# Opening of a Mamba layer kernel: loads in order of use, the first sequence's dt path by halves, the second sequence's convolution among the transposes

## The chip, the cores and the metric

The kernel runs on one core of a Trainium2 chip. The number that counts is the device time of one execution in microseconds (us), lower is better. The core has a matrix engine (TensorE, PE in the profile), a vector engine (VectorE, DVE), a scalar engine (ScalarE, ACT), a general engine (GpSimd, POOL), a queue that issues transfers (SyncE, SP) and 16 DMA engines.

## The reference

Eight sequences of 512 tokens with 128 features pass a Mamba layer; after it come attention and a mixture of experts, which the change doesn't touch. For each sequence the Mamba layer computes:

```python
xn = _layernorm(x, norm_w, norm_b)
x_ssm, z = jnp.split(xn @ W_in, 2, axis=-1)          # 256 channels each
xc = depthwise_conv(x_ssm, conv_w, taps=4) + conv_b
x_conv = _silu(xc)                                   # called u below
dt_low, B_mat, C_mat = jnp.split(x_conv @ W_x, [64, 80], axis=-1)
delta = jax.nn.softplus(dt_low @ W_dt + b_dt)
# for 16 states n, along the 512 tokens:
h = exp(delta * A[:, n]) * h + delta * B[n] * u
y = sum_n h * C[n] + u * D
out = x + (y * _silu(z)) @ W_out
```

## The kernel before

Channels or features lie on the 128 partitions and tokens along the free axis, so the 256 channels are two halves, h = 0 and 1, of 128 x 512 each. Every engine has its own instruction list, written out by hand, and the engines meet only at semaphores; each engine works its list in order, so an instruction that waits holds all that stands behind it.

**The loop over sequences.** `body(i)` runs the 16 states of sequence i. ACT writes `pA` = exp(delta * A) (function `state`, L501), half by half. VectorE runs the recurrence as a scan, `hb` <- `pA`, `bt` or `btp` (L700), half by half. The product delta * u * B is made on VectorE for nine states (`bt`, L688) and on GpSimd for seven (`btp`, L363). GpSimd multiplies by C (`hc`, L378), and PE adds the states up in `pY` (L821). A `pA` half is written only once the scan that read it is over. Between the states of body i stand the steps that prepare sequence i + 1: its convolution (`conv`, PE L778, on `xnT` and the tap weights `wtap`), `silu_in` (ACT L441, L442) and `silu_u` (VectorE L603), `x_proj` (PE L786), `low_copies` (ACT: `dtl` L454 and `rows` L456), `dt_proj` (PE L793), the softplus, and `dtu` = delta * u.

**The opening**, everything ahead of `body(0)`, which the change rewrites:
- SP loads half of x (sequences 0 to 3), eleven weight tensors, the other half of x, and then the attention weights. All eleven weights count on one semaphore, `s_w`. The tap values come through a buffer that is later called `yg`, so the row `yg<-in_L_attn_conv_w` is the load of the taps.
- VectorE computes the layer norm's statistics of a sequence in `token_stats` (`stats` L574, `mv` L578, `mean` and `ve` L580 and L581), and the four `wtap` products (L587). It normalises sequence 0 (`xn`, L591); GpSimd normalises sequences 1 to 7 (`rstd` L329, `xc` L338, `xn` L344).
- PE transposes `xn` into `pY` (L765), in one of two halves by turns, and ACT copies it to `xnT` with the norm's weight and bias (`tokens_in`, L434). A transpose into a half of `pY` waits for the copy out of it.
- For sequence 0 then come `conv`, `silu_in`, `silu_u`, `x_proj`, `low_copies`, `dt_proj`; ACT computes relu (L468), abs (L473) and exp (L475) of each half; then four squares of 128 x 1024 (L481). From these VectorE makes the polynomial of softplus in four steps (`dt_poly`, L624), `delta` (L628) and `dtu` (L615). ACT copies `dtu` to PSUM as `pU` (L462), VectorE makes the first `bt` (L688), and the first scan follows. Until the scans need it, `pA` is unused.

`conv(1, h)`, the second sequence's convolution, waits for `s_dl`, sequence 0's delta, because its output `pre` holds the softplus until then. PE has it at n = 1 and n = 2 of `body(0)`, but since PE has nothing else to do in the first states, it is in fact the first thing there.

## Time and profile before

| | |
|---|---|
| median of 3 runs | 809.0 us (808.64 to 810.63) |
| the profiled execution | 808.74 us |
| its span in the trace | 807.0 us |
| busy in the span: DVE, POOL, PE, ACT | 84%, 79%, 76%, 53% |
| sequence 0 prepared, up to VectorE's first product | 0 to 47.85 us |

A busy share is an average over stages with different limits. The opening is a stage where no engine is busy all the time; the Mamba loop lies from about 48 us to 528 us; attention and experts come after it.

### The profile page before, as it was taken

To read this page: it belongs to the slowest core of one execution; us is meant where nothing else is said; L and a number is where in the kernel's file an instruction comes from. 1 tells how busy PE (TensorE), PEld (TensorE's weight loads), DVE (VectorE), ACT (ScalarE), POOL (GpSimd) and SP (SyncE) were. 2 spreads that over 40 slices of the span, in tenths; PEclk is the share of its full clock that TensorE was granted. 3 is DMA by queue.
4 is the path that set the end of the run, shared out by engine and by line. 5 is a ranking of instruction groups with operands and counts; after the bars stand their busy time and mean duration, and the time that the engine had idled before them with its cause. 6 is when DMAs were issued, how large, how long until landed. Compare 5 with 4: busy or idle time off the path is not lost. (4 is left out here: it accounts for less than half of the span.)

```text
span 807.0 us, 12226 instructions
## 1 busy us (share of the span) xinstructions
PE 616.9 (76%) x2800; PEld 369.1 (46%) x2800; DVE 676.3 (84%) x1375; ACT 428.0 (53%) x910; POOL 641.2 (79%) x437
## 2 busy tenths in 40 slices
PE   2587788798698797798797767769989984399980
PEld 1232333432433432432442423247777774388980
DVE  4598999999999999999999999936888887177774
ACT  1657358367367458457457444325545450267761
POOL 2859999899899899899899899813566677148887
PEclk9979899899899899899899889989999995699995
DMA  6324444354254244354344343041222321767730
GB/s 185 123 115 160 156 155 148 119 169 157 107 169 159 104 169 159 106 167 159 117 156 159 127 155 122 13 79 54 74 67 82 111 94 46 242 207 233 246 133 22
DMA packets 60069, 107.44 MB, mean 133 GB/s; under 512 B 12824, under 2 KB 34534, under 8 KB 60018
## 3 DMA queue, kind: packets, MB, share of 16 engines
q1 hardware_dynamic: 56018, 98.63, 37.2%
q0 software_dynamic: 2784, 6.37, 2.3%
q10 hardware_dynamic: 1216, 1.87, 0.7%
q8 instruction: 20, 0.33, 0.2%
q14 instruction: 31, 0.25, 0.1%
HBM read 82.83 MB, written 11.57 MB: 117 GB/s over the span
## 5 line engine op out<-in xcount | busy, mean ns | idle before, releaser
L378 POOL TENSOR_TENSOR hc<-hb,cR 128x1024 f32<-128x1024 f32 x127 | 297.4, 2358 | 24.0 <-DVE hb L700 23.0
L821 PE MATMUL pY<-hc,ident 128*128 128x512 f32 x508 | 251.1, 628 | 50.9 <-POOL hc L378 38.7
L501 ACT ACTIVATE pA<-delta,aneg 128x512 f32 (+1 forms) x256 | 173.9, 689 | 169.5 <-DVE hb L700 164.8
L821 PEld LDWEIGHTS pY<-hc,ident 128*128 128x128 f32 x508 | 95.3, 197 | 199.2 <-issue 117.3
L700 DVE TENSOR_TENSOR_SCAN hb<-pA,bt 128x512 f32<-128x512 f32 x144 | 167.7, 1199 | 0.3 <-ACT pA L501 0.3
L700 DVE TENSOR_TENSOR_SCAN hb<-pA,btp 128x512 f32<-128x512 f32 x112 | 134.5, 1207 | 10.5 <-ACT pA L501 9.3
L363 POOL TENSOR_TENSOR btp<-dtu,bR 128x1024 f32<-128x1024 f32 x56 | 132.2, 2361 | 4.6 <-DVE dtu L615 4.6
L688 DVE TENSOR_TENSOR bt<-pU,bR 128x1024 f32<-128x1024 f32 x72 | 86.1, 1195 | 1.2 <-ACT pU L462 1.2
L778 PE MATMUL pre<-xnT,wtap 128*128 (+1 forms) x128 | 61.2, 625 | 3.2 <-DVE delta L628 2.1
L1307 ACT ACTIVATE a_pr<-a_pS,a_nmx 128x128 f32<-128x128 f32 x128 | 34.8, 383 | 33.8 <-DVE a_nmx L1402 33.8
L1842 ACT ACTIVATE m_hT<-m_pH,m_w1s 128x128 f32<-128x128 f32 x156 | 42.7, 381 | 12.2 <-PE m_pH L1881 12.0
L624 DVE SCALAR_TENSOR_TENSOR pre<-sq,pre 128x1024 f32<-128x1024 f32 x32 | 39.2, 1224 | 11.7 <-ACT sq L481 11.1
L1750 POOL DMA_INDIRECT out<-m_fo,m_orow x39 | 39.2, 1005 | 10.5 <-issue 9.9
L809 PE MATMUL pre<-xall,ident 128*128 (+1 forms) x60 | 17.8, 394 | 37.1 <-DVE delta L628 36.4
L778 PEld LDWEIGHTS pre<-xnT,wtap 128*128 128x128 f32 x128 | 25.5, 201 | 35.9 <-issue 35.9
L1891 PE MATMUL m_pO<-w,m_hT 128*128 x312 | 38.9, 278 | 3.5 <-ACT m_hT L1842 1.8
L1881 PE MATMUL m_pH<-m_yT,m_w1s 128*128 128x128 f32 x312 | 40.6, 286 | 0.0
L1245 POOL TENSOR_TENSOR a_rs<-a_ve,a_mhalf 128x2 f32<-128x2 f32 x16 | 11.5, 720 | 35.6 <-DVE a_ve L1435 35.6
L1881 PEld LDWEIGHTS m_pH<-m_yT,m_w1s 128*128 128x128 f32 x312 | 39.1, 204 | 0.0
L1273 POOL DMA_INDIRECT ysort<-a_yst,a_pidx x32 | 32.4, 1011 | 8.4 <-issue 8.1
L1891 PEld LDWEIGHTS m_pO<-w,m_hT 128*128 128x128 f32 x312 | 36.5, 192 | 4.8 <-issue 4.8
L1740 POOL TENSOR_TENSOR m_rs<-m_ve,m_mhalf 128x4 f32<-128x4 f32 x21 | 22.5, 1073 | 20.0 <-DVE m_ve L1778 19.7
(218 smaller groups left out, 1067.9 us busy)
## 6 DMA issues: line engine op xcount, KB each, us to landing
bR<-bc_rows SPq DMA_DIRECT2D x64, 512.0 KB, 4.7
cR<-bc_rows SPq DMA_DIRECT2D x64, 512.0 KB, 3.9
m_w1s<-w1x SPq DMA_DIRECT2D x35, 322.0 KB, 3.3
m_rows<-ysort SPq DMA_DIRECT2D x39, 130.0 KB, 2.9
x_grouped<-a_xg SPq DMA_DIRECT2D x64, 32.0 KB, 1.9
w1x<-in_L_ffn_W SPq DMA_DIRECT2D x8, 256.0 KB, 3.3
w<-in_L_ffn_W SPq DMA_DIRECT2D x8, 256.0 KB, 3.9
a_xg<-x_grouped SPq DMA_DIRECT2D x14, 128.0 KB, 2.1
```

What stands on the lines that cost most here:

```text
L363: nc.gpsimd.tensor_tensor(btp[:, k % 2], dtu[:], bR[:, n // 2 % RQ, n % 2].unsqueeze(1).to_broadcast([P, H, L]), ALU.mult).then_inc(s_pb, 1)
L378: nc.gpsimd.tensor_tensor(hc[:, n % HCB], hb[:, n % 4], cR[:, n // 2 % RQ, n % 2].unsqueeze(1).to_broadcast([P, H, L]), ALU.mult).then_inc ...
L501: nc.scalar.activation(pA[:, h], at(delta, i, off=h * L), ACT.Exp, scale=aneg[:, h, n:n + 1]).then_inc(s_a, 1)
L624: nc.vector.scalar_tensor_tensor(pre[:], sq[:, k], quad[k][1], pre[:], ALU.add, ALU.mult).then_inc(s_qa, 1)
L688: nc.vector.tensor_tensor(bt[:, k % BTB], pU[:], bR[:, n // 2 % RQ, n % 2].unsqueeze(1).to_broadcast([P, H, L]), ALU.mult).then_inc(s_db, 1)
L700: nc.vector.tensor_tensor_scan(hb[:, n % 4, h], pA[:, h], b_of[:, h], 0.0, ALU.mult, ALU.add).then_inc(s_h, 1)
L778: mm = nc.tensor.matmul(pre[:, h], wtap[:, k, h * P:(h + 1) * P], tokens(i, k), start=(k == 0), stop=(k == KC - 1))
L821: mm = nc.tensor.matmul(pY[:, h], ident[:], hc[:, n % HCB, h], start=(n == 0), stop=(n == N - 1))
L1750: nc.gpsimd.indirect_dma_start(out=out_rows, out_offset=bass.IndirectOffsetOnAxis(ap=orow[:, q, k:k + 1], axis=0), in_=fo[:, q, k], in_off ...
L1842: nc.scalar.activation(hT[:, n % 2, k, b], pH[n % 2][:, k, b * P:(b + 1) * P], ACT.Relu, bias=w1s[:, n % LQ, k, DF + b:DF + b + 1]).then_i ...
L1881: mm = nc.tensor.matmul(pH[n % 2][:, k, b * P:(b + 1) * P], w1s[:, n % LQ, k, b * P:(b + 1) * P], yT[:, n % 2, k], start=True, stop=True)
L1891: mm = nc.tensor.matmul(pO[n % 2][:, k * DM:(k + 1) * DM], hT[:, n % 2, k, b], w2[:, bass.ds(e, 1), b * DM:(b + 1) * DM].rearrange("p o d ...
```

## The change

**Loads.** x comes in three pieces: sequence 0, sequences 1 to 3, sequences 4 to 7, each with a semaphore of its own (`s_x[0]` to `s_x[2]`). The weights that the first convolution needs (norm weight and bias, `win`, `conv_b`, the taps) count on a new semaphore `s_wc`; the taps are loaded from ACT's queue. The six others count on `s_w`, with `wout` behind the last piece of x.

**Waits.** VectorE waits for `s_wc` ahead of the `wtap` products, makes two of them, normalises sequence 0, and makes the other two. ACT halves `conv_b` and the z half of `win` at once; it waits for `s_w` only behind the first `tokens_in`, and there come `aneg`, `dmat` and `ident2`, ahead of the first `silu_in`. VectorE's `token_stats(4)` lies between the two `silu_u` of sequence 0.

**dt path by halves, for sequence 0 alone.** `x_proj` takes each half as it comes and writes `pA`; `dt_proj` doesn't wait for the copy of `rows`. `first_exps` computes abs and exp of each half into `th`, so `pre` keeps its value; `first_squares` makes four squares of 128 x 512 for one half and relu behind them. `first_poly` makes polynomial, delta and `dtu` of one half and then of the other, through `pA`.

**Second convolution.** `conv(1, h)` waits only for relu of half h (`s_v`), and stands in PE's list between the transposes of sequences 4 to 7. ACT's last four `tokens_in` move into `body(0)`, two behind each of the states 0 and 1.

The core of the diff:

```diff
-                for q in range(XL):
-                    sp.dma_start(xall[:, q * NT // XL:(q + 1) * NT // XL, :],
...
+                load_x(sp, 0, 1, s_x[0])
+                sp.dma_start(nw[:], norm_w.rearrange("(p o) -> p o", o=1)).then_inc(s_wc, 16)
+                sp.dma_start(nb[:], norm_b.rearrange("(p o) -> p o", o=1)).then_inc(s_wc, 16)
+                sp.dma_start(win[:], W_in).then_inc(s_wc, 16)
+                sp.dma_start(cb[:], conv_b.rearrange("(h p) -> p h", p=P)).then_inc(s_wc, 16)
+                load_x(sp, 1, NS // 2, s_x[1])
...
+                load_x(sp, NS // 2, NS, s_x[2])
+                sp.dma_start(wout[:], W_out.rearrange("(h p) n -> p h n", p=P)).then_inc(s_w, 16)
...
         @block.scalar
+                nc.scalar.dma_start(taps, conv_w.rearrange("c o k -> o (c k)").broadcast_to([P, DI * KC])).then_inc(s_wc, 16)
             nc.scalar.preload_act_table_set("exp_and_others")
-            act.wait_ge(s_w, 16 * NWL)
-            nc.scalar.activation(aneg[:], alog[:], ACT.Exp).then_inc(s_an, 1)
...
+            act.wait_ge(s_wc, 16 * NWC)
+            nc.scalar.mul(cbh[:], cb[:], 0.5).then_inc(s_an, 1)
+            nc.scalar.mul(win[:, DI:2 * DI], win[:, DI:2 * DI], 0.5).then_inc(s_an, 1)
...
+            def first_exps(h):
+                act.wait_ge(s_dtp, h + 1)
+                nc.scalar.activation(th[:, h], pre[:, h], ACT.Abs, bias=bdt[:, h:h + 1]).then_inc(s_v, 1)
+                act.wait_ge(s_v, 2 * h + 1)
+                nc.scalar.activation(th[:, h], th[:, h], ACT.Exp, scale=-1.0).then_inc(s_v, 1)
+            def first_squares(h):
+                act.wait_ge(s_v, 4)
+                for k in range(4):
+                    nc.scalar.activation(sq[:, k, h], th[:, h], ACT.Square, bias=a_bias[k][:, 0:1]).then_inc(s_sq, 1)
+                nc.scalar.activation(rv[:, h], pre[:, h], ACT.Relu, bias=bdt[:, h:h + 1]).then_inc(s_v, 1)
...
             def body(i, first=False, last=False):
                 for n in range(N):
                     state(i, n)
+                    if first and n < 2:
+                        for k in range(2):
+                            tokens_in(NS // 2 + 2 * n + k, k)
...
             tokens_in(0, 0)
+            act.wait_ge(s_w, 16 * NWL)
+            nc.scalar.activation(aneg[:], alog[:], ACT.Exp).then_inc(s_an, 1)
...
+            def first_poly(h):
+                for k in range(4):
+                    dve.wait_ge(s_sq, 4 * h + k + 1)
+                    if k > 0:
+                        dve.wait_ge(s_qa, 5 * h + k)
+                    nc.vector.scalar_tensor_tensor(pA[:, h], sq[:, k, h], quad[k][1], th[:, h] if k == 0 else pA[:, h], ALU.add,
+                                                   ALU.mult).then_inc(s_qa, 1)
+                dve.wait_ge(s_qa, 5 * h + 4)
+                dve.wait_ge(s_v, 5 + h)
+                nc.vector.scalar_tensor_tensor(at(delta, 0, off=h * L), pA[:, h], lead, rv[:, h], ALU.mult,
+                                               ALU.add).then_inc(s_qa if h == 0 else s_dl, 1)
...
+                nc.vector.tensor_tensor(dtu[:, h], at(delta, 0, off=h * L), at(u, 0, off=h * L), ALU.mult).then_inc(s_du, 1)
...
                 if isinstance(i, int) and i == 1:
-                    pe.wait_ge(s_dl, 1)
+                    pe.wait_ge(s_v, 5 + h)
...
             transposes(3, 1)
-            with pe.Fori(2, NS // 2) as s2:
-                for k in range(2):
-                    transposes(2 * s2 + k, k)
+            transposes(4, 0)
+            conv(1, 0)
+            transposes(5, 1)
+            conv(1, 1)
+            transposes(6, 0)
+            transposes(7, 1)
```

**What moves on the engines.** SP's list, the loads at its start, before:

```order
L246 DMA xall<-in_L_attn_x 128x16x128
L249 DMA win<-in_L_attn_W_in 128x512
L250 DMA yg<-in_L_attn_conv_w 128x1024
L252 DMA nw<-in_L_attn_norm_w 128x1
L253 DMA nb<-in_L_attn_norm_b 128x1
L254 DMA cb<-in_L_attn_conv_b 128x2x1
L255 DMA wx<-in_L_attn_W_x 128x2x96
L256 DMA wdt<-in_L_attn_W_dt 64x256
L257 DMA bdt<-in_L_attn_b_dt 128x2x1
L258 DMA alog<-in_L_attn_A_log 128x2x16
L259 DMA dsk<-in_L_attn_D 128x2x1
L260 DMA wout<-in_L_attn_W_out 128x2x128
```

and the same stretch of SP's list now:

```order
L236 DMA xall<-in_L_attn_x 128x4x128
L251 DMA nw<-in_L_attn_norm_w 128x1
L252 DMA nb<-in_L_attn_norm_b 128x1
L253 DMA win<-in_L_attn_W_in 128x512
L254 DMA cb<-in_L_attn_conv_b 128x2x1
L236 DMA xall<-in_L_attn_x 128x12x128
L256 DMA wx<-in_L_attn_W_x 128x2x96
L257 DMA wdt<-in_L_attn_W_dt 64x256
L258 DMA bdt<-in_L_attn_b_dt 128x2x1
L259 DMA alog<-in_L_attn_A_log 128x2x16
L260 DMA dsk<-in_L_attn_D 128x2x1
L236 DMA xall<-in_L_attn_x 128x16x128
```

The first piece of x is a quarter of what it was, and the second half of x, which stood behind `wout`, now stands ahead of it.

ACT's list, from the copies behind `x_proj(0)` to state 2 of `body(0)`, as it is now (the exps of `state` are `pA<-delta,aneg`, the `tokens_in` are `xnT<-pY,nb,nw`):

```order
L498 ACTIVATE sq<-th,a_bias 128x512 x4
L499 ACTIVATE rv<-pre,bdt 128x512
L434 ACTIVATE xnT<-pY,nb,nw 128x512
L498 ACTIVATE sq<-th,a_bias 128x512 x4
L499 ACTIVATE rv<-pre,bdt 128x512
L434 ACTIVATE xnT<-pY,nb,nw 128x512
L466 COPY pU<-dtu 128x512 x2
L519 ACTIVATE pA<-delta,aneg 128x512 x2
L434 ACTIVATE xnT<-pY,nb,nw 128x512 x2
L519 ACTIVATE pA<-delta,aneg 128x512 x2
L434 ACTIVATE xnT<-pY,nb,nw 128x512 x2
L519 ACTIVATE pA<-delta,aneg 128x512 x2
```

Before, one row `sq<-pre,a_bias 128x1024 x4` stood for the squares, all `tokens_in` came ahead of the copy to `pU`, and the exps of states 0 to 2 stood together.

PE's list, from the second of sequence 0's projections to the first sum of states, now:

```order
L837 MATMUL pre<-dtl,wdt 128x512 x2
L803 MATMUL pY<-ident,xn 128x128 x8
L818 MATMUL pre<-xnT,wtap 128x512 x4
L803 MATMUL pY<-ident,xn 128x128 x4
L818 MATMUL pre<-xnT,wtap 128x512 x4
L803 MATMUL pY<-ident,xn 128x128 x8
L865 MATMUL pY<-hc,ident 128x512
```

Before, `pre<-xnT,wtap 128x512 x8` stood in one piece behind all the transposes; now each half of it (x4) has transposes behind it.

## Rows read from the trace of the kernel before

**Rows 1.** The page, costliest groups: busy us, mean ns, idle before, releaser.

```profile
L378 POOL TENSOR_TENSOR hc<-hb,cR 128x1024 f32<-128x1024 f32 x127 | 297.4, 2358 | 24.0 <-DVE hb L700 23.0
```

**Rows 2.** Busy time by stretch: start:end, length, PE, PEld, DVE, ACT, POOL, clock, DMA share, GB/s.

```profile
48.00:528.00 480.00, 384.21 (x938) 172.23 (x936) 458.00 (x482) 272.16 (x434) 449.14 (x209) 0.93 0.40 137
...
36.00:40.00 4.00, 0.15 (x1) 0.16 (x2) 0.93 (x1) 4.00 (x6) 3.01 (x3) 0.54 0.98 355
```

**Rows 3.** Timeline, sequence 0: start us, duration us, engine, line, work, [idle before, releaser].

```profile
7.24 0.87 DVE L574 BATCH_NORM_STATS2 stats<-xall 128x6 f32<-128x128 f32 x4 [6.20 <-DMA xall<-in_L_attn_x]
...
11.30 2.18 DVE L587 TENSOR_TENSOR wtap<-win,yg 128x256 f32<-128x256 f32 x4 [2.40 <-DMA wout<-in_L_attn_W_out]
...
13.40 1.10 DVE L591 TENSOR_SCALAR xn<-xall,mean,rstd 128x128 f32<-128x128 f32 x4
...
15.84 0.68 ACT L534 ACTIVATE dmat<-ident,dsk 128x128 f32<-128x128 f32 x2
...
16.08 8.68 PE L778 MATMUL pre<-xnT,wtap 128*128 128x512 f32 x16 [1.04 <-ACT xnT L434]
...
21.37 0.69 ACT L441 ACTIVATE th<-pre,cbh 128x512 f32<-128x512 f32 x1 [4.65 <-PE pre L778]
...
24.80 0.69 ACT L441 ACTIVATE th<-pre,cbh 128x512 f32<-128x512 f32 x1 [2.19 <-PE pre L778]
...
26.07 0.69 DVE L603 SCALAR_TENSOR_TENSOR u<-th,pre 128x512 f32<-128x512 f32 x1 [2.53 <-ACT pre L442]
```

**Rows 4.** The same timeline, from the first projection to the first product and beyond.

```profile
28.42 0.86 DVE L574 BATCH_NORM_STATS2 stats<-xall 128x6 f32<-128x128 f32 x4
...
28.81 0.58 ACT L454 COPY dtl<-pre 64x512 f32<-64x512 f32 x1 [2.07 <-PE pre L786]
...
30.45 0.86 DVE L574 BATCH_NORM_STATS2 stats<-xall 128x6 f32<-128x128 f32 x4
...
31.27 0.69 ACT L468 ACTIVATE rv<-pre,bdt 128x512 f32<-128x512 f32 x1 [0.47 <-PE pre L793]
...
34.91 4.13 ACT L481 ACTIVATE sq<-pre,a_bias 128x1024 f32<-128x1024 f32 x4
...
39.07 5.02 DVE L624 SCALAR_TENSOR_TENSOR pre<-sq,pre 128x1024 f32<-128x1024 f32 x4 [6.57 <-ACT sq L481]
...
44.13 1.22 DVE L628 SCALAR_TENSOR_TENSOR delta<-pre,rv 128x1024 f32<-128x1024 f32 x1
...
47.85 1.23 DVE L688 TENSOR_TENSOR bt<-pU,bR 128x1024 f32<-128x1024 f32 x1 [1.24 <-ACT pU L462]
```

**Rows 5.** Timeline, three issues; then the DMA view's issues with us to landing.

```profile
0.86 0.89 SPq L246 DMA_DIRECT2D xall<-in_L_attn_x  x1
...
3.60 0.43 SPq L250 DMA_DIRECT2D yg<-in_L_attn_conv_w  x1
...
8.94 0.75 SPq L246 DMA_DIRECT2D xall<-in_L_attn_x  x1
...
xall<-in_L_attn_x SPq DMA_DIRECT2D x1, 0.5 KB, 6.5
...
yg<-in_L_attn_conv_w SPq DMA_DIRECT2D x1, 512.0 KB, 5.4
```

**Rows 6.** Timeline, PE's weight loads within the first convolution.

```profile
17.92 0.34 PEld L778 LDWEIGHTS pre<-xnT,wtap 128*128 128x128 f32 x1 [0.52 <-issue]
...
20.31 0.19 PEld L778 LDWEIGHTS pre<-xnT,wtap 128*128 128x128 f32 x1 [0.24 <-issue]
```

**Rows 7.** Timeline, a pair of copies to xnT, and ACT and VectorE in `body(0)`.

```profile
38.91 1.47 ACT L434 ACTIVATE xnT<-pY,nb,nw 128x512 f32<-128x512 f32 x2
...
45.49 9.33 PE L778 MATMUL pre<-xnT,wtap 128*128 128x512 f32 x16 [2.13 <-DVE delta L628]
...
52.70 0.69 ACT L501 ACTIVATE pA<-delta,aneg 128x512 f32<-128x512 f32 x1 [1.56 <-DVE hb L700]
...
54.73 1.20 DVE L700 TENSOR_TENSOR_SCAN hb<-pA,btp 128x512 f32<-128x512 f32 x1
```

More of the change, by code:

```diff
@@ L144, in build_mamba @@
         s_w = sem("weights_loaded")
-        s_x = [sem(f"x_loaded{q}") for q in range(XL)]
+        s_x = [sem(f"x_loaded{q}") for q in range(3)]
+        s_wc = sem("conv_weights_loaded")
         s_id = sem("pool_consts")
@@ L227, in tile_out, with low_out @@
             return pre[:, 0, t * DM:(t + 1) * DM]
+        def low_out(i):
+            return pA if isinstance(i, int) and i == 0 else pre
         assert T == 4
@@ new lines, in _ @@
+                load_x(sp, 0, 1, s_x[0])
[4 more added lines that the diff above has]
+                load_x(sp, 1, NS // 2, s_x[1])
+                sp.dma_start(wx[:], W_x.rearrange("(h p) n -> p h n", p=P)).then_inc(s_w, 16)
@@ L535, in _ @@
             nc.scalar.mul(ident2[:], ident[:], 2.0).then_inc(s_dm, 1)
-            for m in range(2):
-                silu_in(0, m)
+            act.wait_ge(s_an, 4)
+            for h in range(H):
+                silu_in(0, h)
             tokens_in(1, 1)
             low_copies(0)
+            for h in range(H):
+                first_exps(h)
+            first_squares(0)
             tokens_in(2, 0)
-            for h in range(H):
-                dt_relu(0, h)
-                dt_exps(0, h)
-            for k in range(4):
-                dt_square(0, k)
+            first_squares(1)
             tokens_in(3, 1)
-            with act.Fori(2, NS // 2) as s2:
-                for k in range(2):
-                    tokens_in(2 * s2 + k, k)
             dtu_copy(0)
@@ L581, in token_stats, with taps_of @@
                 nc.vector.scalar_tensor_tensor(ve[:, bass.ds(s * T, T)], mv[:, :, 1], EPS, mv[:, :, 1], ALU.add, ALU.max).then_inc(s_ve, 1)
+            def taps_of(k):
+                nc.vector.tensor_tensor(wtap[:, k], win[:, 0:DI], taps.rearrange("p (c k) -> p c k", k=KC)[:, :, k],
+                                        ALU.mult).then_inc(s_prep, 1)
             dve.wait_ge(s_x[0], 16)
             token_stats(0)
-            dve.wait_ge(s_w, 16 * NWL)
-            for k in range(KC):
-                nc.vector.tensor_tensor(wtap[:, k], win[:, 0:DI], taps.rearrange("p (c k) -> p c k", k=KC)[:, :, k], ALU.mult).then_inc(s_prep, 1)
+            dve.wait_ge(s_wc, 16 * NWC)
+            for k in range(2):
+                taps_of(k)
             dve.wait_ge(s_rs, 1)
@@ L592, in _ @@
                                         ALU.mult).then_inc(s_xn, 1)
-            with dve.Fori(1, NS // XL) as s:
+            for k in range(2, KC):
+                taps_of(k)
+            dve.wait_ge(s_x[1], 16)
+            with dve.Fori(1, NS // 2) as s:
                 token_stats(s)
-            for q in range(1, XL):
-                dve.wait_ge(s_x[q], 16)
-            token_stats(NS // XL)
             def silu_u(i, h):
@@ L733, in _ @@
             silu_u(0, 0)
+            dve.wait_ge(s_x[2], 16)
+            token_stats(NS // 2)
             silu_u(0, 1)
-            for s in range(NS // XL + 1, NS - 1):
+            for s in range(NS // 2 + 1, NS):
                 token_stats(s)
-            token_stats(NS - 1)
-            for k in range(4):
-                dt_poly(0, k)
-            first_times_u()
+            for h in range(H):
+                first_poly(h)
             product(0, 0)
@@ L782, in x_proj @@
             def x_proj(i):
-                pe.wait_ge(s_us, 2 * i + 2)
                 for h in range(H):
-                    mm = nc.tensor.matmul(pre[0:R + 2 * N, 0], wx[:, h], at(u, i, off=h * L), start=(h == 0),
+                    if isinstance(i, int) and i == 0:
+                        pe.wait_ge(s_us, h + 1)
+                    elif h == 0:
+                        pe.wait_ge(s_us, 2 * i + 2)
+                    mm = nc.tensor.matmul(low_out(i)[0:R + 2 * N, 0], wx[:, h], at(u, i, off=h * L), start=(h == 0),
                                           stop=(h == H - 1))
@@ L843, in body @@
                             z_proj(i, h, last)
-                    if not last:
+                    if not last and not first:
                         for h in range(H):
@@ L847, in body @@
                                 conv(i + 1, h)
+                    if not last:
                         if n == X_PROJ_AT:
@@ L859, in _ @@
             transposes(1, 1)
+            pe.wait_ge(s_w, 16 * NWL)
             x_proj(0)
```

77 lines of the change are left out of this document (34 added, 43 removed).

## The prediction

> **What bounds the kernel now.** I looked first at the busy time by stretches: in the Mamba loop VectorE works 458 of 480 us [rows 2], while GpSimd, the next one, sits idle ahead of its largest group and waits there for VectorE's scans [rows 1]. So the loop runs at VectorE's pace, and what VectorE does in it isn't changed. Then the timeline of the opening. There nothing is full: VectorE waits for x, then for `wout`, the last of eleven weights, and from then on PE, ACT and VectorE hand sequence 0 to one another, until the first product starts at 47.85 us [rows 3, 4]. VectorE's work from there on is the same before and after, so each us by which that start moves should reach the end. The experts come last and use nothing of the opening. The profiled execution took 808.74 us against a median of 809.0; I subtract from 808.74, since the rows are its own.
>
> **Loads.** The transfers flow one behind the other. The second half of x lands at 8.94 + 6.5 = 15.4 us and `wout` ahead of it at 11.30, so 1 MB takes 4.1 us; the first half is used at 7.24, so its data flows from about 3.1 us, 2.2 us behind its issue at 0.86. The taps land at 3.60 + 5.4 = 9.0, so `win` and taps take 1.8 us together, and the nine other weights the 2.3 us to 11.3, some 0.26 each [rows 3, 5]. In the new order: a quarter of that half of x until 4.1; `win`, taps, two norm vectors and `conv_b` until 4.1 + 1.8 + 0.8 = **6.7**, when `s_wc` is complete; 768 KB of x until 9.8; five weights until 11.1; 1 MB of x until 15.2; `wout` and with it `s_w` at about **15.5**, 4.2 us later than before. The taps go out from ACT's queue; no row shows a load from there in the opening, so between 5.6 (they run beside the others, 1.1 us saved) and 6.7 (they share) I take 6.7: over the first 15 us the transfers run end to end by the rows above, and 1.1 us would be all that another queue could give. The Trainium skill says the same from the other side (DMA: Bandwidth & Descriptors, Issuing engines are not separate DMA queues): transfers from different engines interleave on the same 16 DMA engines and only issue time is saved. By that rule moving the taps is worth one issue on SP and no bandwidth; were it wrong, the first convolution would begin at 9.4 and not at 10.5.
>
> **The first convolution.** Two of the four `wtap` products take 2.18 / 2 = 1.1 us, so normalisation starts at 7.8 instead of 13.40. From there to the first matmul before was 16.08 - 13.40 = 2.7 us (transposes, copy to `xnT`), so it starts at **10.5**; the other two products lie beside the transposes. Its halves were done 5.3 and 8.7 us behind its start (21.37 and 24.80, when ACT takes them), so 15.8 and 19.2 now [rows 3]. But ACT now sits at its wait for `s_w`, with all of `silu_in` queued behind it, until 15.5; then `aneg`, `dmat` and `ident2` are five instructions of at most 128 columns. A `dmat` costs 0.34 [rows 3]; five at that price are 1.7 us, and as two have 32 columns I take 1.4. The first tanh starts at **16.9**, 1.1 us behind the matmuls. From tanh to the end of u are 26.76 - 24.80 = 2.0 us, so u of half 0 ends at 18.9; now `token_stats(4)` stands there, 30.45 - 28.42 = 2.0 us, and u of half 1, whose inputs are there at 20.5, runs from 20.9 to **21.6**. It ended at 26.76. Gain so far 5.2 us.
>
> **To the squares.** From u to the copy of `dtl` were 28.81 - 26.76 = 2.05 us with both halves of `x_proj`; half 0 is now done before, which takes off one matmul of two passes at 0.43, so 1.2: `dtl` at 22.8. From there to ACT's first use of `dt_proj` were 31.27 - 28.81 = 2.46, of which the copy of `rows` was 0.6 (the `dtl` copy took 0.58); without it 1.9: 24.7. ACT's six instructions took 34.91 - 31.27 = 3.64; the two relus now come later, and four take 2.5. Squares start at **27.2** instead of 34.91 [rows 4, 6]: 7.7 us gained.
>
> **The polynomial.** Before, it waited for all four squares (4.13 us). The first half square is ready at 27.8. VectorE has `token_stats` 5 to 7 ahead of it, 21.6 + 3 x 2.03 = 27.7: level. A step of 1024 columns took 5.02 / 4 = 1.26; a half step has no row, and lies between 0.63 (half of that) and the 0.69 of u, which has the same form; with its wait for the step ahead I take 0.70. Per half four steps, delta (0.70) and `dtu` (0.6) make 4.1, so both end at 36.0. ACT keeps ahead of it: squares of half 1 end at 27.2 + 2.3 + 0.6 + 0.75 + 2.3 = 33.2, and VectorE needs the last at 34.0. The copy to `pU` took 47.85 - 46.6 = 1.24 for two halves; one is left behind the end, 0.65. First product at **36.65**, 11.2 us earlier [rows 3, 4].
>
> **What is given back.** ACT's four late `tokens_in` stand between the exps. In the old time scale: the last exp of state 1 ends at 53.4, the pair of copies takes 1.47, the first exp of state 2 ends at 55.5, and VectorE would have begun that scan at 54.73 [rows 7]: **0.8 us** of VectorE's time. The first pair fits, since ACT had 1.5 us of room there. GpSimd's last normalisation ends about 39, later than `dtu` (36.0), but its first `hc` needs scans that end near 41.4. The loads of B and C rows follow `rows` as before and have 12 us where the product needs the first of them.
>
> **Sum:** 11.2 - 0.8 = 10.4 us, 808.7 - 10.4 = **798.3 us**.
>
> **PE's clock.** Within the first convolution the weight loads stand 0.86 us apart at 17.92 and 0.43 at 20.31: the level of 1.2 GHz and then that of 2.4 GHz, after PE had worked since 16.08 [rows 3, 6]. Between 36 and 40 us, when PE was all but idle, the granted clock was 0.54, close to 1.2 GHz [rows 2], and the second convolution took 9.33 instead of 16 x 0.43 = 6.9 us, so some 4.9 us of it ran slowly [rows 7]. The Trainium skill (TensorE: Matmul & The Clock Gate, What you observe) has it that an idle array falls to half rate and sustained activity releases it; by that rule the gap that the new order still has ahead of the transposes of sequence 4 makes `conv(1, 0)` start slowly, and the trace agrees. In numbers of the rows: PE is free from about 26 us until `tokens_in(2)` ends, 27.2 + 2.3 + 0.6 + 0.75 = 30.8. With 4.9 us at half rate and some 0.6 us for four transposes at full rate, `conv(1, 0)` ends at 37.2, transposes of sequence 5 at 37.8, `conv(1, 1)` at 41.2, transposes of sequence 6 at 41.8; ACT wants them at 53.4 - 11.2 = 42.2. That is met with 0.4 us to spare.
>
> **The rivals.**
> - *Half rate holds the second convolution.* `conv(1, h)` now stands in front of transposes that ACT needs inside `body(0)`, with the exps of state 2 behind them. If the clock stays at 1.2 GHz, each half takes 8 x 0.86 = 6.9 us and the transposes of sequence 6 are done at 47.9, 5.7 us late: 799 to 804.0. For it: 0.4 us of room; against it: the rise seen before. Chance 0.13.
> - *The weights come late.* `s_w` now ends with 1 MB of x ahead of it, and behind ACT's wait is everything. Each us later is a us lost; if that piece took twice its 4.1 us, 802.4. Against it: the same piece had landed at 15.4. Chance 0.12.
> - *More is gained.* No stall at state 2, `s_w` before 14.5, taps beside the rest: 798.3 - 0.8 - 0.5 - 1.1 = 795.9; half steps at 0.63 would give 0.7 more, 795.2. Chance 0.10.
> - *Nothing arrives.* GpSimd or a later stage sets the end: 808.7. Against it rows 1 and 2. Chance 0.03.
> - *Slower.* PE's work now comes in shorter bursts, and if the clock stayed at 1.2 GHz through the whole opening, the first convolution costs 16 x 0.86 - 8.7 = 5.1 us more, one matmul each of the two projections 1.8 in all, and the second convolution 5.7: 12.6 against the 10.4 gained, 811.0, and every us of half rate in the loop adds to it, since PE's 384 of 480 us at a clock of 0.93 [rows 2] would be 714 at 0.5. It takes all of these; with the first convolution at its old speed it isn't slower. Chance 0.02.
> - *The forecast*, 796.3 to 800.3 by its own terms (stats, clock, half steps). Chance 0.60.
>
> **How the numbers follow.** A measurement here tells 0.3%, 2.4 us, from no change. Slower comes from its rival and a share of "nothing arrives": 0.03; same 0.03; faster 0.94. The range runs from the lower bound of the gaining case, 795, to 803, which holds the late weights and over half of the held convolution; about 0.15 is left out.
>
> **What the profile of the changed kernel would show.** First matmul at 10.5; ACT's first tanh released by a DMA and the `aneg` group, not by PE, at 16.9; squares at 27.2; first product at 36.65; a gap of 0.8 us ahead of the first `btp` scan, put down to ACT; weight loads of `conv(1, 0)` 0.86 us apart for about five passes. If the first matmul is in time and the first product isn't, the halves are at fault; if both are and the end isn't, VectorE doesn't set the pace.

## The result

The changed kernel takes **805.0 us** (median; 804.7 to 806.79, 6 runs); the kernel before took 809.94 us beside it (808.64 to 811.23, 6 runs). The ratio is 0.9944, with a 95% interval of 0.9929 to 0.9958: faster by 0.4 to 0.7%, some 4.9 us, where 10.4 us were forecast. 805.0 lies above the range of 795 to 803. The profiled execution spans 803.0 us against 807.0 before.

What answers in it to [rows 3] is this timeline of the opening up to the first convolution and the first half of u:

```profile
0.80 0.46 SPq L236 DMA_DIRECT2D xall<-in_L_attn_x  x1
...
6.29 0.87 DVE L596 BATCH_NORM_STATS2 stats<-xall 128x6 f32<-128x128 f32 x4 [5.26 <-DMA xall<-in_L_attn_x]
...
7.88 1.14 DVE L606 TENSOR_TENSOR wtap<-win,yg 128x256 f32<-128x256 f32 x2
...
8.04 1.36 POOL L332 TENSOR_TENSOR rstd<-ve,mhalf 128x4 f32<-128x4 f32 x1 [6.41 <-DVE ve L603]
...
9.44 1.11 DVE L617 TENSOR_SCALAR xn<-xall,mean,rstd 128x128 f32<-128x128 f32 x4 [0.42 <-POOL rstd L332]
...
12.04 1.22 PE L818 MATMUL pre<-xnT,wtap 128*128 128x512 f32 x1 [0.96 <-ACT xnT L434]
...
17.14 0.29 ACT L560 ACTIVATE ident<-ident 128x128 f32<-128x128 f32 x1
...
17.39 0.69 ACT L441 ACTIVATE th<-pre,cbh 128x512 f32<-128x512 f32 x1
...
20.76 0.69 ACT L441 ACTIVATE th<-pre,cbh 128x512 f32<-128x512 f32 x1 [2.13 <-PE pre L818]
...
22.04 0.69 DVE L629 SCALAR_TENSOR_TENSOR u<-th,pre 128x512 f32<-128x512 f32 x1 [1.11 <-ACT pre L442]
```

The reader is to see that the statistics wait until 6.29 us for a piece of x issued at 0.80, and that the path to u runs through the second half of the convolution: the second tanh waits 2.13 us for PE.

The same timeline from the squares on, in answer to [rows 4]:

```profile
28.32 2.56 ACT L498 ACTIVATE sq<-th,a_bias 128x512 f32<-128x512 f32 x4
...
28.75 1.04 POOL L347 TENSOR_TENSOR xn<-xc,rstd 128x512 f32<-128x512 f32 x1 [0.26 <-POOL xc L341]
29.08 1.26 DVE L658 SCALAR_TENSOR_TENSOR pA<-sq,th 128x512 f32<-128x512 f32 x1 [0.50 <-ACT sq L498]
...
30.45 2.30 DVE L658 SCALAR_TENSOR_TENSOR pA<-sq,pA 128x512 f32<-128x512 f32 x3
...
32.78 0.69 DVE L662 SCALAR_TENSOR_TENSOR delta<-pA,rv 128x512 f32<-128x512 f32 x1
...
33.48 1.04 POOL L347 TENSOR_TENSOR xn<-xc,rstd 128x512 f32<-128x512 f32 x1 [1.28 <-PE pY L803]
33.51 1.56 DVE L668 TENSOR_TENSOR dtu<-delta,u 128x512 f32<-128x512 f32 x1
...
38.60 1.04 POOL L347 TENSOR_TENSOR xn<-xc,rstd 128x512 f32<-128x512 f32 x1 [1.66 <-PE pY L803]
...
38.84 1.34 DVE L668 TENSOR_TENSOR dtu<-delta,u 128x512 f32<-128x512 f32 x1
...
40.91 1.22 DVE L726 TENSOR_TENSOR bt<-pU,bR 128x1024 f32<-128x1024 f32 x1 [0.73 <-ACT pU L466]
...
48.50 1.22 DVE L738 TENSOR_TENSOR_SCAN hb<-pA,btp 128x512 f32<-128x512 f32 x1 [0.63 <-ACT pA L519]
```

Three VectorE instructions of 128 x 512, worth 0.69 us each, take 1.26, 1.56 and 1.34, and each of them overlaps a GpSimd `xn` (the normalised tokens of a later sequence). The first product starts 6.9 us earlier than in [rows 4], not 11.2. With the stall at state 2 (VectorE idle for 0.63 us, the product to that scan 0.7 us longer than before), 6.2 are left at the first `btp` scan [rows 7].

From there I followed the lead, that is how much earlier the same work stands than in the kernel before, on to the end. The last scan starts at 514.08 instead of 519.93 us: 5.9. The end comes 4.0 earlier. The loss lies in the attention: from the first maximum of its scores (532.37; before 538.78) to the experts (681.94; before 685.95) it takes 149.57 us instead of 147.17. The largest piece is the last sixteen products of v with the probabilities, before and after:

```profile
668.39 1.97 PE L1561 MATMUL a_pO<-a_v,a_prT 128*128 128x33 f32 x16
```

```profile
662.91 3.60 PE L1610 MATMUL a_pO<-a_v,a_prT 128*128 128x33 f32 x16
```

They run at the two levels of PE's clock, 2.4 and 1.2 GHz (a granted clock of 1.00 and 0.50), as busy time in windows shows (start:end, length, PE, clock, DMA share, GB/s), before and after:

```profile
665.00:670.00 5.00, 4.65 (x36) 0.72 0.15 53
```

```profile
660.00:665.00 5.00, 4.65 (x27) 0.50 0.15 53
```

The granted clock fell to half at 664.4 us before, came back from 667.8 to 671.2 and stayed at half until 701.9; after, it stayed at half from 656.9 to 697.9. In the 5 us stretch of the fall (660 to 665 us before, 655 to 660 after) PE was busy for 3.17 us before and 3.33 after.

### The profile page after: what moved, and what is told of

Read it like the earlier page. It is cut to its first block and busy times, and to the rows that moved or that the text cites. A ratio compares the mean times of both kernels' runs of the same rounds, so it can differ in the third digit from the quotient of the medians.

```text
span 803.0 us, 12234 instructions
## 1 busy us (share of the span) xinstructions
PE 620.6 (77%) x2800; PEld 371.5 (46%) x2800; DVE 679.1 (85%) x1381; ACT 428.6 (53%) x914; POOL 642.0 (80%) x437
## 5 line engine op out<-in xcount | busy, mean ns | idle before, releaser
L865 PE MATMUL pY<-hc,ident 128*128 128x512 f32 x508 | 253.7, 634 | 51.3 <-POOL hc L381 40.6
L1891 ACT ACTIVATE m_hT<-m_pH,m_w1s 128x128 f32<-128x128 f32 x156 | 42.6, 384 | 10.7 <-PE m_pH L1930 10.6
L644 DVE SCALAR_TENSOR_TENSOR pre<-sq,pre 128x1024 f32<-128x1024 f32 x28 | 34.2, 1223 | 5.0 <-ACT sq L485 4.6
```

The costliest lines, as they stand in the source:

```text
L865: mm = nc.tensor.matmul(pY[:, h], ident[:], hc[:, n % HCB, h], start=(n == 0), stop=(n == N - 1))
L1891: nc.scalar.activation(hT[:, n % 2, k, b], pH[n % 2][:, k, b * P:(b + 1) * P], ACT.Relu, bias=w1s[:, n % LQ, k, DF + b:DF + b + 1]).then_i ...
```

## The experiments

Each median was taken beside the kernel before on the same chip, and the ratio in brackets is to it: 808.35 us for `pool_held`, `loads_only`, `no_interleave` and `taps_sp`; 809.03 for `after_again`, `dtu_from_psum`, `tokens_gap` and `best`; 810.15 for the four kernels profiled again; 810.25 for the three `held` and `wout_early`; 809.07 for the last two.

All start times below are of one profiled execution, and the same kernel's opening moves by itself: the first product started at 40.91, 41.14 and 39.68 us in three executions of the changed kernel, and at 47.85 and 49.31 in two of the kernel before. So a start that differs by less than 1.5 us says nothing alone; the durations of single instructions, and what they wait for, do.

**1. GpSimd held back.** The theory: a VectorE instruction with both operands in SBUF waits for the GpSimd instruction that is running.

```diff
-            with pool.Fori(1, NS // 2) as s2:
+            with pool.Fori(1, NS // 2 - 1) as s2:
...
+            pool.wait_ge(s_du, 2)
+            for k in range(2):
+                normalise(NS - 2 + k, k)
```

> The changed kernel, in which GpSimd waits for both halves of dtu before it normalises sequences 6 and 7; the work is the same. Theory: VectorE's dtu steps, which read both operands from SBUF, took 1.56 and 1.34 us because GpSimd was normalising at the same time; with GpSimd idle there they take 0.6 each, and the first product starts 1.7 us earlier, at 39.2 instead of 40.9. Only the product's start is the test: the two late normalisations hold ACT's copies in the loop, so the whole may be 5 to 8 us longer. Rival: a 128x512 dtu simply costs 1.4 us as a half step (its wait for delta included); then the steps and the start at 40.9 stay.

The timeline of VectorE, with the one GpSimd instruction left beside it:

```profile
28.87 1.04 POOL L347 TENSOR_TENSOR xn<-xc,rstd 128x512 f32<-128x512 f32 x1 [0.26 <-POOL xc L341]
...
29.29 1.17 DVE L661 SCALAR_TENSOR_TENSOR pA<-sq,th 128x512 f32<-128x512 f32 x1 [0.59 <-ACT sq L501]
...
33.63 0.69 DVE L671 TENSOR_TENSOR dtu<-delta,u 128x512 f32<-128x512 f32 x1
...
34.24 0.69 DVE L661 SCALAR_TENSOR_TENSOR pA<-sq,th 128x512 f32<-128x512 f32 x1
...
38.09 0.69 DVE L671 TENSOR_TENSOR dtu<-delta,u 128x512 f32<-128x512 f32 x1
```

Both `dtu` and the second `sq` with `th` take 0.69, and the product starts at 39.50. The two `dtu` alone would not prove it: in `after_again` and `after_look`, the changed kernel as it is, GpSimd's `xn` started behind the first `dtu` and not ahead of it, both `dtu` took 0.69, and the second `sq` with `th` took 1.53 in their place. Of the 15 profiles with the path by halves, `pool_held` is the only one in which none of these three is late. In all 15 together 20 instructions with both operands in SBUF are late, and each ends 0.55 or 0.56 us behind the end of the GpSimd instruction that it overlaps (`xn`, once `xc`), whenever it had started: a wait, and not a slower pace.

The stall at state 2 grew to 1.22 us, now put down to GpSimd, and the last scan started at 512.83 us. The median is 806.72 us (0.9969; 0.9952 to 0.9986), no better than the changed kernel's; its attention took 150.67 us.

**2. The operand in PSUM.** Delta of sequence 0 stays in `pA`, ACT copies it to SBUF behind it, and `dtu` reads `pA` and u.

```diff
+                nc.vector.tensor_tensor(dtu[:, h], pA[:, h], at(u, 0, off=h * L), ALU.mult).then_inc(s_du, 1)
```

> The changed kernel, in which delta of sequence 0 is written to PSUM (pA), dtu reads it there, and ACT copies it to SBUF behind the copy to pU: no dtu step has both operands in SBUF. GpSimd is left as it is. Theory (GpSimd holds VectorE off only where both operands come from SBUF): both dtu steps take 0.7 us while GpSimd works, and the first product starts 1.6 us earlier, at 39.3; total 1.5 us below the changed kernel. Rival (any VectorE work is slowed by a working GpSimd): dtu stays at 1.3 to 1.6 us and so does the rest.

```profile
33.33 0.69 DVE L666 TENSOR_TENSOR dtu<-pA,u 128x512 f32<-128x512 f32 x1
...
33.86 1.04 POOL L347 TENSOR_TENSOR xn<-xc,rstd 128x512 f32<-128x512 f32 x1 [1.84 <-PE pY L801]
...
33.94 1.52 DVE L660 SCALAR_TENSOR_TENSOR pA<-sq,th 128x512 f32<-128x512 f32 x1
...
38.62 0.69 DVE L666 TENSOR_TENSOR dtu<-pA,u 128x512 f32<-128x512 f32 x1
```

Both `dtu` take 0.69, but here no `xn` was running when they started, and `after_look` shows the same pattern without this edit: this run doesn't tell the operand from the moment. The wait stands at the next instruction with both operands in SBUF, `sq` and `th`: 1.52. Product at 40.04; 805.58 us (0.9948; 0.9929 to 0.9966).

`best` (experiment 7), which has the same edit, does tell them apart:

```profile
30.81 1.04 POOL L348 TENSOR_TENSOR xn<-xc,rstd 128x512 f32<-128x512 f32 x1 [0.27 <-PE pY L801]
30.85 0.69 DVE L666 TENSOR_TENSOR dtu<-pA,u 128x512 f32<-128x512 f32 x1
31.46 0.94 DVE L660 SCALAR_TENSOR_TENSOR pA<-sq,th 128x512 f32<-128x512 f32 x1
```

Its `dtu` starts 0.04 us behind an `xn` and takes 0.69; in the changed kernel one started 0.03 behind an `xn`, with both operands in SBUF, and took 1.56. The next one here, `sq` with `th`, waits again. GpSimd waits too when it comes second: in `wout_early` two `xn` start 0.13 and 0.03 us behind a `dtu` and take 1.46 and 1.56 us instead of 1.04.

**3. The parts alone.** `loads_only` is the kernel before with the first part of the change; `no_interleave` is the changed kernel without the third (`conv(1, h)` and the late tokens where they were).

> The kernel before with the first part of the change alone: loads in order of use, the taps from ACT's queue, the waits for them, two wtap products ahead of the normalisation, statistics in the new order. Theory: all the gain up to u of half 1 comes from here, so the first matmul starts at 12.0 (before 16.1) and u ends at 22.7; then the whole dt path runs as before, and the first product starts at 43.8, 4.0 us earlier than in the kernel before. Total 4 us under the kernel before if nothing is lost later. Rival: the polynomial of the kernel before waits for work that the loads don't move (the transposes and normalisations of sequences 4 to 7); then the first product stays near 46.

> The changed kernel without its third part: the second convolution is back in body 0 and waits for delta, and ACT's copies to xnT of sequences 4 to 7 are again ahead of the copy to pU. Theory: the third part is worth little or nothing by itself, since it costs 0.7 us at state 2; but ahead of the copy to pU the last copy to xnT needs GpSimd's last normalisation, which ends near 39 to 40, and the transposes, so ACT copies dtu only at about 42 and the first product starts at about 42.3 instead of 40.9: total 0.7 us above the changed kernel. Rival: the copies fit into ACT's idle 3.9 us, the product starts at 40.9 or before and the total is 0.7 us below the changed kernel.

`loads_only`: first matmul at 12.08, u done at 23.50, product at 44.64, last scan 517.25, 804.94 us (0.9949; 0.9932 to 0.9966). That is nearly half of the product's gain (3.2 of 6.9 us) and, within the intervals, all of the kernel's. `no_interleave`: product at 41.73, where ACT's tokens hold the copy to `pU`, so that the product comes 2.54 us behind `dtu` and not 0.73; last scan 513.52, 805.81 us (0.9963; 0.9947 to 0.9978). The third part takes 1.8 us off that wait, but it brings the stall, and nothing of it is seen at the last scan.

**4. The taps.** One line moved from ACT's queue to SP's, behind `win`.

> The changed kernel with the taps loaded from SP's queue behind win, as before, and not from ACT's. Theory: the taps, issued at the same time as the first piece of x, share the DMA engines with it, so that x landed at 6.29 instead of 4.1; behind win they let x go first. The first statistics then start at about 4.5 and not at 6.3; the last of the five loads still lands at about 7.8, so the wtap products don't move and the first matmul comes only 0.4 us earlier (11.6), without the wait for rstd. Rival: the small piece of x is slow by itself (512-byte rows); then the statistics stay at 6.3 and the first matmul comes at 12.0 or later.

```profile
3.50 0.87 DVE L595 BATCH_NORM_STATS2 stats<-xall 128x6 f32<-128x128 f32 x4 [2.46 <-DMA xall<-in_L_attn_x]
...
6.89 1.14 DVE L605 TENSOR_TENSOR wtap<-win,yg 128x256 f32<-128x256 f32 x2 [1.72 <-DMA cb<-in_L_attn_conv_b]
...
10.54 2.07 PE L817 MATMUL pre<-xnT,wtap 128*128 128x512 f32 x2 [0.95 <-ACT xnT L433]
```

x of sequence 0 is used at 3.50 instead of 6.29 us, the taps' products start 1.0 us sooner, the first matmul 1.5 sooner, at the 10.5 us forecast. But u of half 1 ended only 0.3 us sooner (22.38), since PE's granted clock rose 5.5 us behind the first matmul here, and 3.1 us behind it in the changed kernel. 803.35 us (0.9928; 0.9906 to 0.9949).

**5. The gate on the late weights**, that is ACT's wait for `s_w` ahead of the first tanh. `wout` is issued ahead of the last piece of x.

> The changed kernel with one edit: the load of the output weights is issued ahead of the last piece of x instead of behind it, so that the semaphore of the late weights, which gates ScalarE ahead of the first tanh, is complete some 3 to 4 us sooner. Theory of the trace: in the changed kernel the first tanh waited for its matmul and the products u for their tanh, so the gate did not bind. First tanh, u, squares, first product and median all as in the changed kernel (17.4, 22.7, 28.3 and 40.9 us, within 0.5 us where the clock rises at the same place; 805.0 to 805.6 us). Rival, the prediction's (the gate binds as soon as the loads are in order of use): first tanh 1 us or more earlier, product at 39.5 us or earlier, median 804 us or less.

ACT's prologue ends at 13.1 instead of 17.4 us; the first tanh starts at 17.36 (17.39), the second at 20.73 (20.76), u ends at 22.69 (22.72). 805.09 us (0.9935; 0.992 to 0.9949). The gate cost nothing. (The product came at 40.04, because VectorE's steps were less in GpSimd's way.)

**6. The stall at state 2.** Tokens of sequences 4 and 5 between the two copies to `pU`, those of 6 and 7 behind state 0.

> The changed kernel with ACT's copies to xnT of sequences 4 and 5 between the two copies to pU, where ACT was idle for 3.9 us, and those of sequences 6 and 7 behind state 0; nothing behind state 1. Theory: the 0.6 us by which VectorE waited ahead of the first btp scan comes from the pair of copies behind state 1; it goes to 0, the distance from first product to that scan falls from 7.6 to 6.9 us, total 0.7 us lower. Rival: the transposes of sequences 6 and 7 are late and hold ACT behind state 0 instead; then the first scan of state 1 waits for it and nothing is gained.

The stall is gone (first product to first `btp` scan 6.89 us, 7.59 in the changed kernel), but the copy to `pU` waits behind the tokens, and the product comes 1.58 us behind `dtu` and not 0.73: product at 42.09, last scan 513.79, 805.61 us (0.9953; 0.9935 to 0.9971). The 0.7 us went from one wait to another. For scale, the changed kernel unchanged, beside it:

> The changed kernel once more, unchanged, as the reference for the three beside it. Theory: from the last scan to the end of attention its profile lost 1.9 us against the kernel before, because PE's granted clock fell to half earlier there (656.9 against 664.4); where the clock falls within the attention varies from one execution to the next, so this execution may show the fall later, and then 287 us from last scan to end as in the kernel before. Rival: the loss is fixed to the earlier start; then the stretch is 289 us again. The opening should repeat within 0.3 us: first product at 40.9.

It gave 805.3 us (0.9953; 0.9935 to 0.997), product at 41.14, last scan 513.73, attention 149.50.

**7. Together.** `best`: taps behind `win` on SP, `xn` ahead of all four `wtap` products, `wout` ahead of the last piece of x, delta through PSUM, tokens as in 6.

> The changed kernel with everything that the runs so far point to: taps from SP's queue behind win, normalisation of sequence 0 ahead of all four wtap products, wout ahead of the last piece of x, delta of sequence 0 through PSUM, copies to xnT in ACT's gap. Theory: first matmul at 8.9 (12.0 in the changed kernel), u of half 1 ends at 19.6 (22.7), squares at 25.2, first product at 36.2 (40.9), no stall at the first btp scan: last scan 5.4 us earlier than in the changed kernel, total near 799.6. Rival: as loads are no longer late, VectorE's statistics or GpSimd's normalisations become the bound of the opening; then u ends later than 20.5 or the polynomial waits, and the first product is not before 37.5.

First matmul at 9.00, both `dtu` 0.69, product at 37.34, no stall, last scan 510.01, attention 147.61; 801.98 us (0.9914; 0.9896 to 0.9932). That is short of what I expected. The product came 1.1 us later than 36.2: u was 0.4 us late, the two `sq` with `th` still waited for GpSimd (1.27 and 0.94 us), and the copy to `pU` came 0.3 us later behind ACT's other work. The median is 2.4 us above 799.6.

**8. Where the lead goes: chance?** Four kernels profiled once more, unchanged.

> The kernel before, unchanged, profiled a second time. The question is the end of the attention, where the changed kernel's lead fell from 5.9 to 4.0 us in the two profiled executions. Theory of chance (the granted clock of TensorE falls and comes back at points that differ from execution to execution, and the stretch between the first maximum of the scores and the start of the experts is 147 us or 149 to 151 us accordingly): a second execution of the kernel before can take 149 to 151 us there, against 147.17 in the first. Theory of the earlier start (the change moves that stretch against the clock for good): 147.0 to 147.4 us again. Median 808.5 to 810 us either way.

> The changed kernel, unchanged, profiled a third time, for the same question. Theory of chance: the attention stretch is anywhere in 147 to 151 us (it was 149.57 and 149.50 in the two executions so far). Theory of the earlier start: 149.4 to 149.7 us once more. Median 804.5 to 806 us.

> The version with the loads alone, unchanged, profiled a second time: its first execution took 146.90 us for the attention stretch, so that it ended as early as the changed kernel although its last scan came 3.2 us later. Theory of chance: 147 to 151 us now, and a median over its executions that is 1 to 3 us above that of the changed kernel. Theory of the earlier start: 146.7 to 147.2 us again, and a median equal to the changed kernel's within 0.5 us.

> The fastest version so far, unchanged, profiled a second time: 147.61 us for the attention stretch in its first execution, with the last scan 9.9 us ahead of the kernel before. Theory of chance: 147 to 151 us now, so an end at 797 to 801 us by the profile. Theory of the earlier start: 147.4 to 147.9 us again. The last scan starts at 509.5 to 510.8 us by either.

The attention took 147.14, 150.67, 147.24 and 148.93 us; the medians were 809.15, 805.62, 806.36 and 801.78 us. Kernels without the path by halves took 146.9 to 147.2 in all four executions so far; those with it 148.9 to 150.7 in nine of ten. Neither theory: `best` differs between its two executions, the rest go by kernel.

**9. When the attention starts?** One, two or three small loads, one after the other, hold back x and the taps.

```diff
+                for k in range(K):
+                    sp.dma_start(nw[:], norm_w.rearrange("(p o) -> p o", o=1)).then_inc(s_hold, 16)
+                    sp.wait_ge(s_hold, 16 * (k + 1))
```

> The changed kernel with its whole opening held back: the first piece of x and the taps are issued only when one small load (of the norm weights) has landed, about 2 us later by the transfers of that size. Everything behind it is as it was. Theory of the fixed place (the end of the attention takes 147 us when the last scan starts at 515.6 us or later, as in four profiled executions, and 149 to 151 us when it starts at 511.8 to 514.1 us, as in seven): first matmul 13.5 to 14.2 us, last scan 515.5 to 516.5 us, attention 147.0 to 147.3 us, so an end within 0.5 us of the changed kernel's, and a median equal to its own (805.0 to 805.6 us): 2 us of delay that cost nothing. Theory of chance: median 2 us above, 807 to 808 us, and the attention anywhere in 147 to 151 us.

> As held_1, with two small loads, one after the other, ahead of the first piece of x: about 4 us later. Theory of the fixed place: last scan 517.5 to 518.5 us, attention 147.0 to 147.3 us, median 806.5 to 807.5 us. Theory of chance: median 809 to 810 us, that of the kernel before, and the attention anywhere in 147 to 151 us.

> As held_1, with three small loads ahead of the first piece of x: about 6 us later, so that the last scan starts where it started in the kernel before (519.9 us). Theory of the fixed place: attention 147.0 to 147.3 us and a median of 808.5 to 809.5 us. Theory of chance: median 811 to 812 us, above the kernel before, with the attention anywhere in 147 to 151 us.

Last scan at 514.85, 517.09 and 519.27 us, attention 149.01, 149.55 and 149.52, medians 806.16, 808.62 and 811.14 us. The theory of the fixed place falls. `held_3` starts its last scan 0.7 us ahead of the kernel before and is 0.13% slower (1.0013; 1.0003 to 1.0024): about 2 us (0.7 + 1.1) go to something that the changed kernel brings along.

**10. The place in the code.** Instruction by instruction, VectorE runs through the attention in step in all kernels up to 30.0 us from the first maximum. There those with the path by halves stand still, and "issue" says that they wait for nothing that the profile shows (changed kernel):

```profile
562.31 0.17 DVE L1433 CAST a_pidx<-a_pos 128x2 uint32<-128x2 f32 x1
562.76 0.60 DVE L1504 TENSOR_SCALAR a_yn<-a_ro,a_mv,a_rs 128x128 f32<-128x128 f32 x2 [0.28 <-issue]
```

A second gap of 0.27 us lies 59 us on. Both stood in all 14 such executions and in none of the four others, which have such gaps elsewhere (0.29 us ahead of a copy of positions in the kernel before). The two last runs change only how many instructions VectorE has ahead of it, 6 more than `loads_only` and 21 more than the changed kernel:

```diff
+            for k in range(21):
+                nc.vector.memset(spare[:, k:k + 1], 0.0)
```

> The version with the loads alone, and six more instructions on VectorE: one-element memsets at its very start, where it waits for x anyway. VectorE then has the 1381 instructions of the changed kernel instead of 1375. Theory of the place in the code (VectorE, waiting for nothing that the profile shows, stands still for 0.27 to 0.28 us ahead of two of the attention's yn products, the 60th and the 249th instruction from the first maximum, in all 14 profiled executions of kernels with 1381 instructions and in none of the four with 1375): the two gaps are there, and the attention takes 0.4 us more than 146.9 to 147.2 us, or 149 to 151 us where the clock then misses the last sixteen products with the probabilities. Median up to 2 us above 805 to 806.4 us. Rival (the gaps and the later clock come from the dt path's own work or from the time at which the attention starts): no gaps at these places, attention 146.9 to 147.3 us.

> The changed kernel, and 21 more one-element memsets at VectorE's very start, where it waits for x anyway. Theory of the place in the code: the two gaps move 21 instructions forward, to copies of oT, ahead of which VectorE waits 0.53 us for TensorE, and are hidden there; no gap ahead of the yn products, attention at least 0.35 us shorter up to its 300th VectorE instruction, and 147.0 to 147.3 us in all where the clock comes back in time, so a median of 803 to 805 us. Rival: gaps and attention as in the changed kernel (149.5 to 150.7 us), median 805.0 to 805.6 us. Opening and loop as in the changed kernel by either.

`loads_pad6`: no gap at these two places, attention 147.40, 805.95 us (0.9962; 0.9948 to 0.9975). My count of six was not the right measure of the place. `after_pad21`: neither gap ahead of `yn`, attention 146.78, last scan 513.32, span 800.0, **802.93 us** (0.9923; 0.9903 to 0.9944).

```profile
562.17 0.17 DVE L1436 CAST a_pidx<-a_pos 128x2 uint32<-128x2 f32 x1
562.26 0.60 DVE L1507 TENSOR_SCALAR a_yn<-a_ro,a_mv,a_rs 128x128 f32<-128x128 f32 x2
```

Twenty-one instructions that do nothing, at a place where VectorE waits anyway, take the loss out of the attention, and the last sixteen products take 1.95 us again. What the whole kernel gains is less certain: 0.9923 of the kernel before, against 0.9944, 0.9953 and 0.9954 for the changed kernel, is 1.7 to 2.5 us, but the intervals overlap and the two didn't run beside one another.

The gaps belong to a place in the instruction list. Numbered from 0 over all of VectorE's records in the trace, those at semaphores included, the two gaps of the changed kernel stand at numbers 1435 and 1691, 256 apart, in all 14 executions. `after_pad21` has one of 0.26 us at 1691 again, where a copy out of PSUM (`a_ro`) now stands. The gap of the kernel before is at 1553, in both executions of it and of `loads_only`; in `loads_pad6` that place is quiet, and a gap of 0.29 us stands at 1809, 256 further on. Not every place 256 further shows a gap (the kernel before has none at 1809).

## Why the prediction was wrong

The direction and the mechanism were right, and two terms of the sum and one assumption were not. Of the 6.4 us missing in the profiled execution (10.4 forecast, 4.0 found), 4.3 are missing at the first product (40.91 instead of 36.65), 0.4 within the loop, and 1.8 behind it; the stall gave 0.1 back.

- **"I take 6.7" for `s_wc`.** Mis-sized, and for a reason that I had weighed only for the taps: they share the DMA engines with the piece of x issued beside them. I forecast that piece at 4.1 us; it came at 6.3. The weights followed at 7.8, `rstd` took 1.36 and ended behind both `wtap` products, and the first matmul started at 12.04, not 10.5. `taps_sp` restores it to 10.54, with the weights at 6.9. The Trainium skill's rule that I cited (DMA: Bandwidth & Descriptors, Issuing engines are not separate DMA queues) says as much: another queue gives no bandwidth. I used it to deny a gain, not to ask what is delayed.
- **The gate on `s_w` and `token_stats(4)`.** Neither bound behind the first half: the path went through the second half of the convolution, whose start had slipped. From first matmul to u took 10.7 instead of 11.1 us, which gave 0.4 back. `s_w` was complete at 16.2 instead of 15.5, and `wout_early` shows the gate at nothing. From u to the squares 5.6 us, as forecast.
- **"A half step ... I take 0.70. Per half ... 4.1, so both end at 36.0": the step that failed most.** From the first step to the end of `dtu` there were 11.1 us, not 8.2. A dependent step takes 0.77, so a half without disturbance is 4.55 (34.24 to 38.78 in `pool_held`), 0.9 for both. The other 2.0 are the three instructions that wait for GpSimd's `xn`: 0.57 + 0.87 + 0.65 above their 0.69. In `after_again` and `after_look` one instruction waits, 0.84 us, and the stretch takes 9.9 us: the loss of this step is 2.9 us in the one execution and 1.7 in the other two, by where `xn` falls. I had looked at GpSimd for when it is done, not for what it does to VectorE meanwhile. The Trainium skill (SBUF — State Buffer, SBUF: two separate sides) has a rule for it: VectorE with two SBUF inputs and GpSimd exclude one another for a whole instruction. The runs agree: `sq` with `th` and `delta` with `u` wait, while `pA` with `rv`, `sq` with `pA` and `pA` with `u`, one of them in PSUM, take 0.69 or 0.70 in the opening of every profile, beside `xn` too. GpSimd's side is seen in the two `xn` of `wout_early`, and in `rstd`, which takes 1.45 instead of 1.01 when a late VectorE instruction is still running as it starts (29.75 and 34.48 us in the changed kernel).
- **The stall at state 2.** 0.8 forecast, 0.7 found, put down to ACT as said. But it isn't a loss of its own that can be saved by moving the tokens: `tokens_gap` turned it into a wait for the copy.
- **PE's clock in the opening.** `conv(1, 0)` took 4.89 us with its first passes at half rate, `conv(1, 1)` 3.60, and nobody waited for them beyond that stall. The rivals of half rate, of late weights and of "slower" did not occur. But I took the length of the first convolution, 8.7 us, from one execution. It took 8.7, 10.2 and 9.2 us in three executions of the changed kernel and 8.7 and 10.0 in two of the kernel before, as the granted clock rose 3.1, 6.2, 4.3, 3.2 and 5.9 us behind its first matmul. Over 1 us of the opening is chance, in both kernels; the first profiles of both were at the short end, so that 8.7 agreed by luck.
- **"Each us by which that start moves should reach the end."** It did through the loop: 6.2 us at the first `btp` scan, 5.9 at the last. It did not through the attention, where 2.4 us were lost, and the rest of the tail gave 0.6 back. The loss goes with a VectorE gap that moves with the instructions ahead of it: `after_pad21` shows that the path by halves doesn't need it and that it can be undone without touching the work. The gaps keep their place in the count of VectorE's instructions, 256 apart, while the work moves over it; that they come from the supply of instructions is argued from this, since no record shows a fetch. How a gap of 0.28 us becomes 2 is shown in part: work that comes later meets PE's fall to half rate at another point. At the same fall, 125.5 to 125.7 us behind the first maximum, the clock came back at 129.0 in the kernels whose work stood at most 0.4 us late, and did not where it stood 1.5 us late (`after_look`, `no_interleave` and three others: the gap, and a short stretch at half rate some 33 us in, 565.7 to 569.2 in `no_interleave`); there the sixteen products took 3.60 instead of 1.97. Why other executions, the changed kernel's first among them, have the fall 1 to 6 us earlier or later, and `best` one of each kind, stays open.

`best` shows what the repaired terms are worth together: 3.3 us below `after_again`, which ran beside it, 3.7 at the last scan. It was not run with the gaps moved as well.

## What to carry to other kernels

When work on VectorE is cut up and moved, write beside each piece what GpSimd does at that moment, and price each VectorE instruction with two SBUF operands for the wait (up to 0.87 us here); one operand in PSUM frees it. Read such a price from more than one execution, since it depends on which of the two starts first. A load issued from a second queue beside the first needed one is not free, even if it is small against the total: what it delays is the piece that everything waits for. And where a gain is still there at the end of one stage and gone in the next, compare instruction by instruction from a common point, since a change in the number of instructions alone can shift gaps in a stage that it doesn't touch.

## What the runs showed that I had not expected

- x of sequence 0, 256 KB, was in use 2.7 us after its issue when alone at the head (`taps_sp`) and 5.5 us with 512 KB of taps from ACT's queue beside it.
- A VectorE instruction of 128 x 512 with two SBUF operands that was held by GpSimd's `xn` or `xc` ended 0.55 or 0.56 us behind it, all 20 times; with one operand in PSUM it took 0.69 or 0.70 us beside the same instruction.
- VectorE stood still for 0.26 to 0.29 us "for nothing" at places 256 apart in the count of its instructions, in every execution of a kernel alike; 21 one-element memsets far ahead of them put other work there, and the attention took 146.78 us instead of 149.5 to 150.7.
- The same sixteen products took 1.97 or 3.60 us by whether the granted clock came back in the middle of a stretch at half rate.
